# Second layer's mixing: the row loop and the key loop joined, the key sum made by TensorE

**Profiler page.** One profiled execution on the slowest core, in us unless ns is written; L12 is line 12 of the kernel. 1 busy time (PEld: TensorE's weight loads), 2 busy tenths in 40 slices (PEclk: granted clock), 3 DMA queues, 4 the chain that ended last, 5 costly groups with the idle time before them and its releaser, 6 DMA issues.

```text
span 1698.1 us, 19668 instructions
## 1 busy us (share of the span) xinstructions
PE 1502.5 (88%) x7209; PEld 1201.1 (71%) x7209; DVE 880.7 (52%) x1634; ACT 518.9 (31%) x1083; POOL 325.9 (19%) x223
## 2 busy tenths in 40 slices
PE   2789996899999596498999998899799999999997
PEld 2577775578778574388887876777477778788885
DVE  5622344786524423647442247659666633256654
ACT  2322214671101122323213322347444453311110
POOL 4000002001100122435011221011410124034233
PEclk9899999999999698599999999999799999899999
DMA  5000264001003644301210012100000003011101
GB/s 160 27 16 0 91 211 162 1 25 63 26 24 118 216 124 133 102 0 44 70 59 26 25 58 78 42 27 1 0 1 1 25 1 102 10 38 50 37 25 61
DMA packets 53233, 96.82 MB, mean 57 GB/s; under 512 B 5461, under 2 KB 13705, under 8 KB 52880
## 3 DMA queue, kind: packets, MB, share of 16 engines
q1 hardware_dynamic: 49536, 88.47, 16.0%
q0 software_dynamic: 3600, 7.03, 1.5%
HBM read 69.37 MB, written 26.11 MB: 56 GB/s over the span
## 4 chain that ended last, share of the span: by engine, by line
PE 69%; DVE 16%; DMA 6%; ACT 4%; issue 4%; SPq 0%; DVEq 0%; ACTq 0%; POOLq 0%
PE PS L2471 14%; PE PS L2472 14%; PE PS L2473 14%; PE PS L3080 4%; PE PS L2732 3%; PE PS L2733 3%; PE PS L2669 2%; PE PS L2891 2%; PE PS L2908 2%; PE PS L2746 2%; PE PS L2747 2%; DVE chmax L2360 1%; DMA x_mix<-xq 1%; PE PS L3059 1%; DVE LNS L1651 1%
## 5 line engine op out<-in xcount | busy, mean ns | idle before, releaser
L3080 PE MATMUL PS<-P,VX 125*128 125x250 f32 (+3 forms) x352 | 126.1, 441 | 0.0
L2360 DVE TENSOR_REDUCE chmax<-PS 125x1 f32<-125x500 f32 (+2 forms) x144 | 76.0, 547 | 58.5 <-PE PS L3013 30.2
L1613 ACT ACTIVATE P<-PS 125x250 f32<-125x250 f32 (+3 forms) x176 | 73.7, 431 | 96.7 <-PE PS L3069 56.9
L3013 PE MATMUL PS<-KA,QA 128*125 128x500 f32 (+2 forms) x144 | 75.1, 551 | 10.3 <-DVE chmax L2360 4.5
L2746 PE MATMUL PS<-y_hi,AT 125*125 125x512 f32 x200 | 81.5, 407 | 2.4 <-DVE y_lo L2288 2.4
L942 POOL TENSOR_TENSOR WA_hi<-WA_was,zero 128x2048 fp32r<-128x2048 f32 x6 | 22.2, 3705 | 305.7 <-PE PS L2669 107.1
L2747 PE MATMUL PS<-y_lo,AT 125*125 125x512 f32 x200 | 80.4, 402 | 0.0
L3059 PE MATMUL PS<-QA,KA 128*125 128x250 f32 (+1 forms) x176 | 77.7, 441 | 2.0 <-ACT P L1613 2.0
L1394 ACT ACTIVATE hE_was<-PS,cols 128x500 f32<-128x500 f32 (+1 forms) x48 | 29.3, 610 | 160.7 <-PE PS L2473 160.7
L2034 DVE SCALAR_TENSOR_TENSOR acc<-PS,gate,acc 125x512 f32<-125x512 f32 x70 | 52.6, 751 | 42.0 <-PE PS L2473 41.8
L1187 ACT ACTIVATE LNS<-LNS 125x1 f32<-125x1 f32 x50 | 10.1, 203 | 199.9 <-DVE LNS L1653 199.9
(11 more groups left out here) (509 smaller groups left out, 4309.1 us busy)
## 6 DMA issues: line engine op xcount, KB each, us to landing
mW_was<-in_L_ffn_W_dram SPq DMA_DIRECT2D x16, 512.0 KB, 4.0
x_t<-in_x_dram SPq DMA_DIRECT2D x20, 250.0 KB
y_slots<-ysl SPq DMA_DIRECT2D x17, 256.0 KB, 2.0
W2all<-in_L_ffn_W_dram SPq DMA_DIRECT2D x8, 512.0 KB
W1all<-in_L_ffn_W_dram SPq DMA_DIRECT2D x8, 512.0 KB
x_mixed<-x_t SPq DMA_DIRECT2D x10, 250.0 KB
x_rows<-xnS SPq DMA_DIRECT2D x10, 250.0 KB
x_two<-X SPq DMA_DIRECT2D x10, 250.0 KB
```

The source lines that it names most:

```text
L1613: drain(act.activation(P[g % NP][:, off:w], bank(key)[0:TILE, off:w], ACT.Exp), key)
L2360: ins = dve.tensor_reduce(chmax[:, a, i, q:q + 1], bank(key)[0:TILE, 0:piece_width(i, q)], AX_X, ALU.max)
L3013: ins = pe.matmul(o[:, 0:even_w], QA[:, h, blk(i, TILE)], KA[:, h, 500 * q:500 * q + even_w], start=True, stop=not diagonal)
L3080: ins = pe.matmul(o[:, off:w], VX[:, b, j, DH * a:DH * a + 2 * DH], P[g % NP][:, off:w], start=(j == 0), stop=(j == last_key(c)))
```

**Starting point.**

| what | value |
|---|---|
| time, 3 runs | 1701.73 us median (1692.08 to 1703.88) |
| the profiled execution | 1699.8 us, its span 1698.1 us |
| TensorE (PE) matmul busy | 1502.5 us, 88% of the span, 7209 instructions |
| VectorE (DVE) busy | 880.7 us, 52% |
| ScalarE (ACT) busy | 518.9 us, 31% |
| GpSimd (POOL) busy | 325.9 us, 19% |
| chain that ended last | PE 69%, DVE 16%, DMA 6%, ACT 4%, issue 4% |
| mean granted TensorE clock | 0.946 of full speed |

**Reference program.**

```python
x = x + _L0_ffn_ref(_layernorm(x)[None], ...)[0]      # each row takes its one expert's row
xn = _layernorm(x)
x = x + _L1_gnn_ref(xn, ...) + _L1_mix_ref(xn[None], L1_mix_W_qk)[0]

def _L1_mix_ref(x, W_qk):
    qk = jnp.einsum('bnc,dc->bnd', x, W_qk).reshape(B, N, 2, C)
    q = jax.nn.elu(qk[:, :, 0]) + 1.0
    k = jax.nn.elu(qk[:, :, 1]) + 1.0
    kv = jnp.einsum('bnd,bne->bde', k, x)
    z = 1.0 / (jnp.einsum('bnd,bd->bn', q, k.sum(axis=1)) + EPS)
    return jnp.einsum('bnd,bde,bn->bne', q, kv, z)
```

**Change tried.** There is one loop of NT + 3 steps on TensorE (NT + 4 on VectorE and ScalarE). Step i transposes tile i, makes the keys of tile i - 1 and multiplies the keys of tile i - 3 into `kv`. On VectorE a step begins with the low part of the transpose of tile i - 1, then normalises tile i, takes min of the keys of tile i - 2, the low part of the keys of tile i - 3, the row addition and statistics of tile i + 1, and the elu sum of the keys of tile i - 2. On ScalarE, Exp and Sqrt now stand in the same loop. The key sum is made by two more matmuls for each tile (a stationary matrix of ones of 64 columns) in a PSUM bank, copied to a row and transposed inside the first group of query products. The key weights are loaded earlier and into another place (`rawq1`), and split before the loop. Three buffers instead of six hold gathered rows; the normalised tile is written into the place of its own low part. The transposes use one PSUM bank, the keys two. The load and the split of the query weights (`Wqk0`) are moved as well.

```diff
 NXS = 3
-NYG = 6
...
-        yg = [at(f"yg{r}", [125, D], F32, S[1] + 2048 * r + 4096 * (r // 4)) for r in range(NYG)]
+        yg = [at(f"yg{r}", [125, D], F32, S[1] + 2048 * r) for r in range(NXS)]
+        rawq1 = at("rawq1", [128, FB, D], F32, S[4] + 10240)
...
-        kx = [at(f"kx{r}", [125, D], F32, S[1] + 2048 * r) for r in range(3)]
-        kacc = at("kacc", [125, D], F32, S[1] + 6144)
-        kp = [Pair(f"kp{r}", [125, D], S[1] + 8192 + 4096 * r) for r in range(2)]
-        ksum = Pair("ksum", [128, FB, 2], S[1] + 16384)
+        kx = [at(f"kx{r}", [125, D], F32, S[1] + 6144 + 2048 * r) for r in range(2)]
+        kp = [Pair(f"kp{r}", [125, D], S[1] + 10240 + 4096 * r) for r in range(2)]
+        ksrow = at("ksrow", [2, D], F32, S[1] + 18432)
+        onesK = at("onesK", [125, 64], F32R, S[2] + 20032)
+        ksum = Pair("ksum", [128, FB, 2], S[3] + 20288)
...
-        plan_ring([("xt", 2, i) for i in range(NT)])
+        plan_ring([("xt", 2, i) for i in range(NT)], (0,))
...
-        LOW = (0, 1, 2, 3)
         for b in range(FB):
             plan(("kv", b), 4 + b)
-        plan_ring([("k2", i) for i in range(NT)], LOW)
+        ring_at[0] = 0
+        plan_ring([("k2", i) for i in range(NT)], (1, 2))
+        plan(("ka",), 3)
         plan(("ks",), 3)
         ring_at[0] = 0
         NQ = N // QC
-        QKAT = 5
+        SPLITQ = 5
...
+            for i in range(NT - WIDE, NT):
+                x_stored(sp, ("xn", i))
+            completed(sp, ("xt", 1, NT - 1))
+            sp.wait_ge(wt_out[names.index("Wqk1") % 2], 16 * (names.index("Wqk1") // 2 + 1))
+            sp.dma_start(rawq1[:], natural(WT["Wqk1"])).then_inc(unit_in[1], 16)
             for n in range(SLOTS):
                 carried(sp, ("xD", n))
                 sp.dma_start(Ys[128 * n:128 * (n + 1), :], ysl[n % NXS][:]).then_inc(ys_out[n % NXS], 16)
-            load_transposed("Wqk1")
+            load_transposed("Wqk0")
             xdv = xd.rearrange("(t p) d -> t p d", p=TILE)
             for i in range(NT):
                 r, n = out_no[("xm0", i)]
                 sp.wait_ge(x2_done, i + 1)
                 sp.dma_start(xdv[i], X1[:, i, :]).then_inc(x_out[r], 16)
-            load_transposed("Wqk0")
...
             def gather(t):
-                if t >= NYG:
-                    pool.wait_ge(x2_done, t - NYG + 1)
-                pool.indirect_dma_start(out=yg[t % NYG][:], out_offset=None, in_=Ys[:],
+                if t >= NXS:
+                    pool.wait_ge(x2_done, t - NXS + 1)
+                pool.indirect_dma_start(out=yg[t % NXS][:], out_offset=None, in_=Ys[:],
                                         in_offset=bass.IndirectOffsetOnAxis(ap=pos[:, t:t + 1], axis=0))\
                     .then_inc(row_taken(t)[0], 16)
 
@@ -1055,26 +1057,18 @@
                 pool.wait_ge(ys_out[r], 16 * len(range(r, SLOTS, NXS)))
             completed(pool, ("xD", SLOTS - 1))
             carried(pool, ("xD", SLOTS - 1))
-            for t in range(NYG):
+            for t in range(NXS):
                 gather(t)
+            pool.memset(onesK[:].bitcast(F32), 1.0).then_inc(ones_k, 1)
             for i in range(NT):
+                completed(pool, ("xt", 2, i))
                 pool.wait_ge(ln_hi, NT + i + 1)
-                pool.tensor_tensor(xn2.lo[:, i, :], xnm[i % 2][:], xn2.hi32[:, i, :], ALU.subtract)\
+                pool.tensor_tensor(xn2.lo[:, i, :], xn2.lo32[:, i, :], xn2.hi32[:, i, :], ALU.subtract)\
                     .then_inc(xn2_lo, 1)
-                if i + NYG < NT:
-                    gather(i + NYG)
-
-            pool.wait_ge(xn2_lo, NT)
-            completed(pool, ("xt", 2, NT - 1))
-            for i in range(NT - WIDE, NT):
-                x_stored(pool, ("xm0", i))
-            pool.memset(kacc[:], 0.0).then_inc(kacc_done, 1)
-            for i in range(NT):
-                if i == 1:
+                if i + NXS < NT:
+                    gather(i + NXS)
+                if i == SPLITQ:
                     split("Wqk0")
-                carried(pool, ("k2", i))
-                pool.wait_ge(kacc_done, i + 1)
-                pool.tensor_tensor(kacc[:], kacc[:], kx[i % 3][:], ALU.add).then_inc(kacc_done, 1)
...
-            def qk_high(b):
-
-                if b == 0:
-                    act.wait_ge(unit_in[1], unit_no["Wqk1"][1])
-                act.activation(WB.hi[:, b, :], WB.lo32[:, b, :], ACT.Copy).then_inc(pair_hi, 1)
+            act.wait_ge(unit_in[1], unit_no["Wqk1"][1])
+            completed(act, ("xD", SLOTS - 1))
+            for b in range(FB):
+                act.activation(WB.hi[:, b, :], rawq1[:, b, :], ACT.Copy).then_inc(pair_hi, 1)
...
+            def k_high(i):
+                carried(act, ("k2", i))
+                if i >= 2:
+
+                    act.wait_ge(k_used, i - 1)
+                act.activation(kp[i % 2].hi[:], kx[i % 2][:], ACT.Copy).then_inc(k_hi, 1)
 
             ln_sqrt(2, 0)
-            for i in range(NT + 1):
-                if i >= 1:
-                    ln_T_hi(2, i - 1, xnT)
+            for i in range(NT + 4):
+                if 0 <= i - 3 < NT:
+                    k_high(i - 3)
                 if i < NT:
                     act.wait_ge(ln_xnf, lnno[(2, i)] + 1)
-                    act.activation(xn2.hi[:, i, :], xnm[i % 2][:], ACT.Copy).then_inc(ln_hi, 1)
+                    act.activation(xn2.hi[:, i, :], xn2.lo32[:, i, :], ACT.Copy).then_inc(ln_hi, 1)
+                if 0 <= i - 2 < NT:
+                    act.wait_ge(k_min, i - 1)
+                    act.activation(kx[i % 2][:], kx[i % 2][:], ACT.Exp).then_inc(k_exped, 1)
+                if i < NT:
+                    ln_T_hi(2, i, xnT)
                 if i + 1 < NT:
                     ln_sqrt(2, i + 1)
-                if 0 <= i - QKAT < FB:
-                    qk_high(i - QKAT)
-            act.wait_ge(xn2_lo, NT)
-            for i in range(NT):
-                act.wait_ge(k_min, i + 1)
-                act.activation(kx[i % 3][:], kx[i % 3][:], ACT.Exp).then_inc(k_exped, 1)
-                carried(act, ("k2", i))
-                if i >= 2:
-
-                    act.wait_ge(k_used, i - 1)
-                act.activation(kp[i % 2].hi[:], kx[i % 3][:], ACT.Copy).then_inc(k_hi, 1)
+            for i in range(NT - WIDE, NT):
+                x_stored(act, ("xm0", i))
...
-            def qk_low(b):
+            for b in range(FB):
                 dve.wait_ge(pair_hi, b + 2)
-                dve.tensor_tensor(WB.lo[:, b, :], WB.lo32[:, b, :], WB.hi32[:, b, :], ALU.subtract).then_inc(pair_lo, 1)
+                dve.tensor_tensor(WB.lo[:, b, :], rawq1[:, b, :], WB.hi32[:, b, :], ALU.subtract).then_inc(pair_lo, 1)
+
+            def k_below(i):
+                completed(dve, ("k2", i))
+                if i >= 2:
+                    dve.wait_ge(k_ready, i - 1)
+                dve.tensor_scalar(kx[i % 2][:], bank(("k2", i))[0:TILE, :], 0.0, None, ALU.min).then_inc(k_min, 1)
+
+            def k_above(i):
+                dve.wait_ge(k_exped, i + 1)
+                drain(dve.scalar_tensor_tensor(out=kx[i % 2][:], in0=bank(("k2", i))[0:TILE, :], scalar=0.0,
+                                               in1=kx[i % 2][:], op0=ALU.max, op1=ALU.add), ("k2", i))
+
+            def k_low(i):
+                dve.wait_ge(k_hi, i + 1)
+                dve.tensor_tensor(kp[i % 2].lo[:], kx[i % 2][:], kp[i % 2].hi32[:], ALU.subtract).then_inc(k_ready, 1)
 
             x2_(0)
-            for i in range(NT + 1):
+            for i in range(NT + 4):
+                if 0 <= i - 1 < NT:
+                    ln_T_lo(2, i - 1, xnT)
                 if i < NT:
-                    if i >= 2:
-                        completed(dve, ("xt", 2, i - 2))
-                        dve.wait_ge(xn2_lo, i - 1)
-                    ln_norm(2, i, X1[:, i, :], xnm[i % 2][:])
-                    if i + 1 < NT:
-                        x2_(i + 1)
-                if i >= 1:
-                    ln_T_lo(2, i - 1, xnT)
-                if 0 <= i - QKAT < FB:
-                    qk_low(i - QKAT)
-
...
-            for i in range(NT):
-                key = ("k2", i)
-                ps = bank(key)[0:TILE, :]
-                completed(dve, key)
-                if i >= 3:
-                    dve.wait_ge(kacc_done, i - 1)
-                    dve.wait_ge(k_ready, i - 2)
-                dve.tensor_scalar(kx[i % 3][:], ps, 0.0, None, ALU.min).then_inc(k_min, 1)
-                dve.wait_ge(k_exped, i + 1)
-                drain(dve.scalar_tensor_tensor(out=kx[i % 3][:], in0=ps, scalar=0.0, in1=kx[i % 3][:],
-                                               op0=ALU.max, op1=ALU.add), key)
-                dve.wait_ge(k_hi, i + 1)
-                dve.tensor_tensor(kp[i % 2].lo[:], kx[i % 3][:], kp[i % 2].hi32[:], ALU.subtract).then_inc(k_ready, 1)
+                    ln_norm(2, i, X1[:, i, :], xn2.lo32[:, i, :])
+                if 0 <= i - 2 < NT:
+                    k_below(i - 2)
```

(134 more changed lines are left out.)

**Predicted.** VectorE bounds the row loop, TensorE the key loop; joined, 15 us start, 46 us full steps and endings of 6, 3.5, 3.5 us save 22 us, less 2.5 us hand-over: net 19.5 us, 1682 us, range 1673 to 1695.

**Effect.** New time over old: 0.9883, so faster.

The changed kernel takes 1677.77 us (median of 7 runs, 1675.44 to 1682.97), the kernel before 1696.06 us (7 runs, 1691.64 to 1703.88). The ratio is 0.9883, with a 95% interval from 0.9862 to 0.9903: 1.2% faster, about 20 us. The forecast was 1682 us, against 1701.73 us for the three runs of before that were known then.

The account below looks back on a forecast made before the run.

Parts of the forecast that it names:

- the overlap: Row loop bound by VectorE and key loop bound by TensorE, joined, cover each other; end 22 us earlier.
- The step: Full joined step: TensorE 6.4 us, VectorE 5.8 us; taken as 6.6 us, with Sqrt delaying the next normalisation.
- My sum for VectorE: VectorE per joined step: 3.9 us row step, less 0.7 us weight split, plus 2.5 us key work: 5.8 us.
- The sum: Joined loop from first normalised tile at 674.5 to its end at 748.5 instead of 770.8 us, 22 us earlier.
- The start: First tile normalised at 674.5 us, then three starting steps of the joined loop, partly at half clock, 15 us.
- the seven full steps: Middle of the joined loop, seven steps of 6.6 us: 46 us.
- the end: Last three steps of the joined loop: 6, 3.5 and 3.5 us.
- Gathers with three buffers and the query weights' split on GpSimd should stay hidden: In the joined loop, the row gathers and GpSimd's split of the query weights were to stay hidden.
- The key sum's hand-over: Between loop and first queries, copy and transpose of the key sum hold VectorE by about 2.5 us.
- Table loads: ScalarE in the joined loop changes between Exp and Sqrt: two table loads of 1.28 us in each step.
- The way to slower: Short waits and table loads keep TensorE at half clock: full step 12 us, time 1728 us; over 1% slower, chance 0.04.

Follow-up runs that it names:

- the three variants without a gain: Changed kernel with the two loops taken apart (1704.7 us), with the transpose's low part last (1704.03 us), and the latter with two transpose banks (1703.0 us).
- the three with the gain: Changed kernel with the query weights' split off GpSimd (1675.13 us), with the key weights' load later (1677.47 us), with fewer matmuls with the ones (1678.45 us).

**Why the prediction was right.**

- **Main cause.** The gain is mostly the overlap of a loop that VectorE bound (36.4 us with TensorE busy for 30% of it, and at half clock) with a loop that TensorE bound. From the first row addition to the last matmul into `kv` ("the loop" below) the two take 78.5 us joined instead of 98.9 us, 20.4 us less. With the two loops taken apart again and everything else of the change kept, they took 103.7 us and the kernel 1704.7 us, 0.3% above the kernel before (1698.16 us in the same runs). So without the overlap the smaller parts, as they stand in this kernel, bring nothing. That run overstates the overlap, though: with three gather buffers every third row waited, 9.3 us in all, which the joined loop mostly hides. Taking these off leaves 94.4 us, an estimate that no run tests, and about 16 of the 20.4 us for the overlap.
- **The step.** I took 26 matmuls and four transposes on TensorE, 6.4 us, and added 0.2 us for the square root: 6.6 us. Undisturbed steps took 6.43 us without a gap on TensorE. With 16 of the 20 matmuls that make the key sum left out they took 6.0 us, so TensorE sets the pace; the key sum costs 0.4 to 0.5 us a step. My sum for VectorE, 3.9 less 0.7 and 2.5 more, is 5.7 and not 5.8 us; nothing hangs on it.
- **The sum.** The loop was to end 22 us earlier; it became 20.4 us shorter. A full step is one in which TensorE transposes one tile, makes the keys of another and multiplies those of a third. The start was 1 us shorter than forecast (from the first row addition to the first full step 16.8 us instead of 17.8), the seven full steps 3.1 us longer (49.3 instead of 46.2), the end 0.7 us shorter (12.3 instead of 13).
- **The step of the argument that failed: "Gathers with three buffers and the query weights' split on GpSimd should stay hidden".** It is the split that was not. While GpSimd split them, in operations of 3.61 and 4.66 us, a normalisation on VectorE took 4.12 instead of 0.55 us and a low part of the keys 4.47 instead of 0.68 us. These are the two long steps, 9.21 and 7.85 us. With the split made by ScalarE and VectorE in the last four steps, the loop took 74.3 us, 4.2 us less. I had counted VectorE's work, not what holds it up; the 0.8 us of slack per step could not take an 8 us block. Of the gathers one showed: the fourth tile's left TensorE idle for 2.74 us, within the starting steps.
- **A cost that the forecast had not: the early load of the key weights.** It lies ahead of the loop, beside the gathers of the first layer's slots, and the stretch there grew from 99.0 to 102.2 us. With the load issued half the slots later it was 99.0 us again.
- **The key sum's hand-over, forecast at 2.5 us.** The first min of the queries starts 5.0 us after the loop's end (752.93 against 747.9), before 2.5 us (773.09 against 770.6): exactly 2.5 us. But up to the next mixture of experts only 0.6 us of it are left (256.8 against 256.2 us), which is less than the scatter of that stretch among the eight traces (255.4 to 259.2 us), so what the hand-over costs the kernel is not shown.
- **The sum of what was measured** is 20.4 less 3.1 less 0.6, or 16.7 us; the ratio gives 1.17% of 1696 us, 19.8 us, with an interval from 16.5 to 23.4 us (the two medians differ by 18.3 us). So the forecast of 19.5 us agrees better with the whole time than its parts allow, and that is luck: it lacked the 3.1 us, took the loop's gain 1.6 us too large (22 against 20.4 us) and the hand-over 1.9 us too dear (2.5 against 0.6 us). Part of what is left between 16.7 and 19.8 us may lie behind the next mixture of experts' first normalisation. From there to the end the kernel before and the three variants without a gain took 671.3 to 672.0 us, and the changed kernel and the three with the gain 666.5 to 669.0 us, with the same work. Why is open.
- **Table loads.** Two a step were forecast and came (15 of 1.28 us). VectorE waited 1.6 us in all for the square root. The Trainium skill, "ScalarE: Activation LUTs", section "Table sets: the hidden batching unit", says that Exp followed by Sqrt costs two loads and advises to batch by set. The trace agrees on the loads. In the undisturbed steps they cost nothing that can be measured, because ScalarE was not the one waited for: 5.3 of 6 us busy beside a TensorE without gaps.
- **The way to slower did not come.** I had feared that the many short waits keep TensorE at half clock, with full steps of 12 us and 1728 us in all (seven steps that long add 38 us, to 1720 us; where the rest comes from I did not say). The clock was granted in full from 678.5 us on, in the first key product. How near it was shows the order of VectorE's step: with the low part of the transpose last instead of first, TensorE idled for 4.3 and 4.5 us in the early steps, the clock fell back to half (0.74 on average from 680 to 700 us), the loop took 105.2 us and the kernel 1704.03 us. With the loops joined but this order wrong, nothing is gained.

**What to carry to other kernels.**

Two consecutive loops with different limiting engines are worth joining when each engine's work per joined step, counted from the rows, stays below the sum; here 6.4 us on TensorE and 5.8 us on VectorE replaced 3.9 and 5.45 us one after the other. Test the overlap with the loops taken apart in the same code, and look for costs that only the separate loops show. The order inside the step is part of the change: put first what the next product of the leading engine waits for. An engine with slack is not free to be blocked: keep long GpSimd operations on SBUF out of a loop in which VectorE is nearly full, and count what a load moved forward runs beside.

**What the runs showed of the hardware that was not expected.**

VectorE stands still while GpSimd works on SBUF, for some operations and not for others. From the timeline of the changed kernel (start us, us, engine, line):

```profile
702.33 4.12 DVE L1656 TENSOR_SCALAR xn_was<-X,LNS 125x512 f32<-125x512 f32 x1
702.55 3.61 POOL L946 TENSOR_TENSOR WA_hi<-WA_was,zero 128x2048 fp32r<-128x2048 f32 x1
706.24 4.66 POOL L955 TENSOR_TENSOR WA_lo<-WA_was,WA_hi 128x2048 fp32r<-128x2048 f32 x1
706.38 0.68 DVE L2172 TENSOR_SCALAR kx<-PS 125x512 f32<-125x512 f32 x1
...
706.98 4.47 DVE L2181 TENSOR_TENSOR kp_lo<-kx,kp_hi 125x512 fp32r<-125x512 f32 x1
710.87 1.72 POOL L1066 TENSOR_TENSOR xn_lo<-xn_was,xn_hi 125x512 fp32r<-125x512 f32 x1
711.37 1.77 DVE L2159 SCALAR_TENSOR_TENSOR X<-yg,gred,X 125x512 f32<-125x512 f32 x1
```

The two long operations of VectorE end 0.3 and 0.55 us after GpSimd's, so they waited for its end. The min of the keys, which reads PSUM, ran beside GpSimd in its usual 0.68 us. The Trainium skill, "SBUF — State Buffer", section "Who interferes with whom", has it so: a VectorE instruction with two SBUF inputs contends with a GpSimd instruction that reads SBUF, one in a two-port mode contends with GpSimd too, and whoever issues first blocks the other fully for the whole instruction. The trace agrees that the block is full, with 4.47 us for 0.68 us. On who comes first it does not decide: the normalisation's recorded start lies 0.22 us ahead of GpSimd's, and yet it was held to the end of GpSimd's operation. The run without GpSimd's split confirms the price: there the normalisations of these steps took 0.55 to 0.63 us and the low parts of the keys 0.68 us. In the kernel before, a shorter wait of this kind stood in every key step (1.22 instead of 0.68 us for the low part, beside GpSimd's addition of the keys). It cost nothing between the first and the last tile, since TensorE was behind.

Whether the clock falls in the loop's first steps differs from trace to trace with almost the same code. In the changed kernel and in the one with the query weights' split moved, the clock rose after about five matmuls of the first key product; the wait for the fourth tile's gather, 2.74 and 2.73 us of idle TensorE, was not followed by half clock. With the key weights loaded later and with fewer matmuls for the key sum, the clock rose only after nine to eleven matmuls; a shorter wait, 2.17 and 2.18 us, was followed by about 3.4 us at half clock, and the loop's start took 2.0 and 2.3 us longer. So the length of the wait alone does not decide it; what does, no run here shows. A stretch beside a clock change thus differs by 2 us from trace to trace, as much as the effects of two of the experiments.
